# Gate rows laid out by head in DRAM, and the two triangles of a visit side by side in SBUF

**Trace summary.** One profiled execution on the slowest core, in us unless ns is written; L12 is line 12 of the kernel. 1 busy time (PEld: TensorE's weight loads), 2 busy tenths in 40 slices (PEclk: granted clock), 3 DMA queues, 4 the chain that ended last, 5 costly groups with the idle time before them and its releaser, 6 DMA issues. The chain is left out here.

```text
span 4959.1 us, 79770 instructions
## 1 busy us (share of the span) xinstructions
PE 4168.5 (84%) x27938; PEld 2779.4 (56%) x27938; DVE 2709.3 (55%) x7137; ACT 2247.7 (45%) x6159; POOL 630.6 (13%) x555
## 2 busy tenths in 40 slices
PE   5888848888889488886899999999999999978667
PEld 3545524444455265564666666666666666654344
DVE  3653346776733466676565666666666666432442
ACT  1541115565611354453555566655555656532112
POOL 0000000000000133333111111111111111111011
PEclk8879878998989688897999999999999999989779
DMA  2000010000000466666333333333333333222002
GB/s 67 1 4 26 7 35 2 2 2 2 2 22 7 89 166 167 155 156 167 79 78 77 78 73 80 80 80 80 80 80 79 79 78 79 62 72 68 12 25 79
DMA packets 596626, 318.92 MB, mean 64 GB/s; under 512 B 420176, under 2 KB 568336, under 8 KB 596240
## 3 DMA queue, kind: packets, MB, share of 16 engines
q1 hardware_dynamic: 593168, 305.53, 25.4%
q0 software_dynamic: 3072, 8.39, 0.5%
HBM read 195.94 MB, written 117.88 MB: 63 GB/s over the span
## 5 line engine op out<-in xcount | busy, mean ns | idle before, releaser
L2067 ACT ACTIVATE d_heads_VP<-d_heads_chain,d_GALL 128x128 f32<-128x128 f32 x512 | 187.8, 367 | 666.0 <-PE d_heads_chain L1969 664.5
L2213 DVE SCALAR_TENSOR_TENSOR d_heads_S<-d_heads_S,d_GALL,d_heads_chain 128x128 f32<-128x128 f32 x768 | 232.5, 344 | 439.5 <-PE d_heads_chain L1974 439.5
L1677 DVE SCALAR_TENSOR_TENSOR d_front_CY<-d_front_proj,d_CW,d_front_CY 128x511 f32<-128x511 f32 (+2 forms) x384 | 273.6, 745 | 205.3 <-ACT d_front_CY L1595 200.7
L582 ACT ACTIVATE b_heads_PR<-b_heads_sc,b_heads_NM 128x384 f32<-128x384 f32 (+3 forms) x512 | 265.6, 523 | 250.2 <-DVE b_heads_NM L647 249.9
L528 PE MATMUL b_heads_tp<-all_ident,b_heads_PR 128*128 128x128 f32 x1280 | 233.8, 304 | 79.8 <-ACT b_heads_PT L590 29.3
L1883 PE MATMUL d_heads_value<-all_XT,d_heads_WVZ 128*128 128x512 f32 x512 | 272.3, 615 | 26.6 <-DMA d_heads_WVZ<-w_d_qkvz 26.6
L1553 PE MATMUL d_front_proj<-all_XT,d_front_WKQ 128*128 128x512 f32 x512 | 258.7, 652 | 33.4 <-DMA d_front_WKQ<-w_d_qkvz 33.4
L2191 DVE SCALAR_TENSOR_TENSOR d_heads_CY<-d_heads_value,d_CW,d_heads_CY 128x511 f32<-128x511 f32 (+2 forms) x384 | 284.9, 742 | 1.8
L2146 POOL TENSOR_TENSOR d_heads_RM<-d_heads_MS,d_heads_mhalf 128x4 f32<-128x4 f32 x128 | 130.3, 1018 | 1203.7 <-DVE d_heads_MS L2226 1203.7
L1904 PE MATMUL d_heads_value<-d_heads_WVZ,all_XT 128*128 128x256 f32 x1024 | 273.2, 390 | 11.3 <-DVE d_heads_CY L2191 11.3
L528 PEld LDWEIGHTS b_heads_tp<-all_ident,b_heads_PR 128*128 128x128 f32 x1280 | 150.5, 151 | 231.9 <-ACT b_heads_PR L582 173.2
(11 more groups left out here) (316 smaller groups left out, 8978.8 us busy)
## 6 DMA issues: line engine op xcount, KB each, us to landing
d_kq<-d_front_KQ SPq DMA_DIRECT2D x64, 768.0 KB, 6.7
d_heads_KQ<-d_kq SPq DMA_DIRECT2D x64, 768.0 KB, 4.9
d_heads_GE<-d_gerows SPq DMA_DIRECT2D x128, 256.0 KB, 10.2
d_front_GR<-d_grows SPq DMA_DIRECT2D x32, 512.0 KB, 21.2
d_it<-d_front_LI SPq DMA_DIRECT2D x64, 256.0 KB, 6.1
d_l<-d_front_LI SPq DMA_DIRECT2D x64, 256.0 KB, 4.0
d_heads_ITB<-d_it SPq DMA_DIRECT2D x128, 128.0 KB, 2.7
d_heads_INV<-d_l SPq DMA_DIRECT2D x256, 32.0 KB
```

The costliest lines, as they stand in the source:

```text
L582: nc.scalar.activation(PR[p % 2][j][:, 0:width(p)], SC[p % 2][j][:, 0:width(p)], ACT.Exp, bias=NM[:, u % 2, t, slot:slot + 1], scale=-1.0 ...
L1677: stt(y, FB[2 * (i % 2) + c][:, 0:SEQ - j], CW[:, n, 3 - j:4 - j], y, ALU.mult, ALU.add).then_inc(convstep if j < 3 else convs, 1)
L2213: stt(S[:, h, :], S[:, h, :], gate(i, GEL0 + h, c), R[h][:, HD:2 * HD], ALU.mult, ALU.add).then_inc(su, 1)
```

**Timings so far.**

| what | before |
|---|---|
| median of 3 runs | 4974.28 us (4962.31 to 4982.28) |
| profiled execution, its own time | 4960.95 us |
| its span in the trace | 4959.1 us |
| TensorE busy | 4168.5 us (84%) |
| VectorE busy | 2709.3 us (55%) |
| ScalarE busy | 2247.7 us (45%) |
| GpSimd busy | 630.6 us (13%) |
| DMA packets | 596626 (420176 of them under 512 B) |
| DMA bytes | 318.92 MB |

**Reference program.**

```python
g = jnp.cumsum(g.reshape(Bq, H, nc, chunk_size), axis=-1)
decay_mask = jnp.exp(jnp.clip(g[..., :, None] - g[..., None, :], -30.0, 30.0))
decay_mask = decay_mask * jnp.tril(jnp.ones((chunk_size, chunk_size), jnp.float32))
attn = -(jnp.einsum('bhcid,bhcjd->bhcij', k_beta, k) * decay_mask)
...
g_exp = jnp.exp(jnp.clip(g, -30.0, 30.0))
...
qk = jnp.einsum('bhid,bhjd->bhij', q_c, k_c)
intra = jnp.where(mask_upper1, 0.0, qk * dm_c)
v_prime = v_c - jnp.einsum('bhld,bhde->bhle', kcd_c, state)
inter = jnp.einsum('bhld,bhde->bhle', q_c, state) * ge_c[..., None]
```

**Patch.** grows and gerows change from one row of 128 tokens per tile and head to one row of 2048 tokens per head. A tile of rows is therefore stored with four DMAs of 32 partitions each in place of one. A read of a head's rows becomes one run of 8 KB for each partition in delta_front, and of 2 KB in delta_heads, where both were runs of 512 B. The LI buffers hold first one triangle of all eight chunks and then the other, where the two alternated chunk by chunk; their stores read 2 KB from each partition where they read eight pieces of 256 B.

```diff
@@ delta_gates
+        def by_head(dst, tt):
+            return dst.rearrange("h (q t n) -> h t q n", t=TB, n=P)[:, tt]
...
             sp.wait_ge(rows, 1)
-            sp.dma_start(grows.rearrange("(q p) n -> p q n", p=P), rowsb[:, :, :]).then_inc(st, 16)
+            for tt in range(TB):
+                sp.dma_start(by_head(grows, tt), rowsb[HV * tt:HV * tt + HV, :, :]).then_inc(st, 16)
             sp.wait_ge(rows, 2)
-            sp.dma_start(gerows.rearrange("(q p) n -> p q n", p=P), rowse[:, :, :]).then_inc(st, 16)
-            sp.wait_ge(st, 48)
+            for tt in range(TB):
+                sp.dma_start(by_head(gerows, tt), rowse[HV * tt:HV * tt + HV, :, :]).then_inc(st, 16)
+            sp.wait_ge(st, 16 + 32 * TB)
@@ head_rows
-    return rows.rearrange("(t h) n -> h t n", h=HV)[2 * g + h:2 * g + h + 1, :, :].broadcast_to([n, NT, P])
+    return rows[2 * g + h:2 * g + h + 1, :].broadcast_to([n, NT * P])
@@ delta_front
-        LI = [s.sb(f"LI{r}", [P, NCH, 2, CHUNK]) for r in range(8)]
+        LI = [s.sb(f"LI{r}", [P, 2, NCH, CHUNK]) for r in range(8)]
...
-                    sp.dma_start(GR[g % 2][h * CHUNK:(h + 1) * CHUNK].rearrange("p b c n -> p (b c n)")
-                                 .rearrange("p (t n) -> p t n", n=P), head_rows(grows, g, h, CHUNK)).then_inc(gr[g % 2], 16)
+                    sp.dma_start(GR[g % 2][h * CHUNK:(h + 1) * CHUNK].rearrange("p b c n -> p (b c n)"),
+                                 head_rows(grows, g, h, CHUNK)).then_inc(gr[g % 2], 16)
...
-                    sp.dma_start(l_d[i].rearrange("p (c n) -> p c n", c=NCH), LI[i % 8][:, :, 0, :]).then_inc(lst[i % 8], 16)
+                    sp.dma_start(l_d[i].rearrange("p (c n) -> p c n", c=NCH), LI[i % 8][:, 0, :, :]).then_inc(lst[i % 8], 16)
...
-                sp.dma_start(it_d[i].rearrange("p (c n) -> p c n", c=NCH), LI[i % 8][:, :, 1, :]).then_inc(itst[i % 8], 16)
+                sp.dma_start(it_d[i].rearrange("p (c n) -> p c n", c=NCH), LI[i % 8][:, 1, :, :]).then_inc(itst[i % 8], 16)
...
-                    x = LI[(g * BATCH + b) % 8][:, :, 0, :]
+                    x = LI[(g * BATCH + b) % 8][:, 0, :, :]
...
-                    tt(LI[i % 8][:, 4 * q:4 * q + 4, :, :],
+                    tt(LI[i % 8][:, :, 4 * q:4 * q + 4, :].rearrange("p k c n -> p c k n"),
@@ delta_heads
-                    sp.dma_start(GE[i % 2][:, h, :].rearrange("p (t n) -> p t n", n=P),
-                                 head_rows(gerows, g, h, P)[:, b * TB:(b + 1) * TB, :]).then_inc(gel[i % 2], 16)
+                    sp.dma_start(GE[i % 2][:, h, :], head_rows(gerows, g, h, P)[:, b * SEQ:(b + 1) * SEQ]
+                                 ).then_inc(gel[i % 2], 16)
@@ delta_net
-    grows, gerows = (nc.dram_tensor(n, [NT * HV, P], F32, kind="Internal").ap() for n in ("d_grows", "d_gerows"))
+    grows, gerows = (nc.dram_tensor(n, [HV, NT * P], F32, kind="Internal").ap() for n in ("d_grows", "d_gerows"))
```

**After the run.** Change in run time: -3.2%.

The kernel after takes 4818.39 us (median of 4 runs, 4808.58 to 4821.82) beside 4969.46 us before (4 runs, 4962.31 to 4982.28): a ratio of 0.968 as recorded with the runs, with a 95% interval of 0.9667 to 0.9694 (the two medians, divided, give 0.9696). The profiled execution has a span of 4816.6 us, 142.5 us less than before.

What follows compares the result with a forecast made beforehand. The prediction took a DMA wait to set the pace in the delta layer's first half. Its sum was 4974 - 87 (wait) - 15 (start and end) - 8 (clock) + 2 (small stores) = 4866 us, range 4815 to 4925.

Steps and rivals of the forecast that it cites:

- the wait: First half of the delta layer: ScalarE waits for key and query stores, TensorE for ScalarE; about 87 of 101.8 us winnable.
- start and end: Where the delta layer's first half starts and ends behind the same transfers: about 15 us to be won.
- the clock: First half of the delta layer: TensorE, granted 0.88, is granted more once it no longer stops; some 8 us won.
- Why the loads and stores were slow: Stores of keys queue behind bursts in short runs; with far fewer packets, DMA engines drain a burst in under half the time.
- the small stores: Six more small stores of gate rows, counted against the gain at some 2 us.
- The second half: Second half of the delta layer: TensorE busy 958.60 of 1000 us, so shorter loads of rows gain nothing.
- The ways to less or to slower: Half the wait stays: about 4920 us; or 8 KB runs land later than 21.2 us: about 5050 us (slower: chance 0.03).

**Why the prediction was right in direction and short in size.**

The prediction was 4866 us with a range from 4815 to 4925 us; the kernel took 4818.39 us, at the lower edge of the range. The change took off 151 us (4969.46 to 4818.39) where the sum had 108. In the traced executions, which differ by 142.5 us, 87.6 us stand against its 87 for the wait, 17.6 against its 15 for start and end, and 47.0 against its 8 for the clock; 9.7 us were lost behind the front, where the sum had nothing. The other 8.5 us arise because the traced execution before (4960.95 us) was faster than the median.

**The main cause.** In the kernel before, the 16 pieces (512 B each) of a head's gate rows lay exactly 16,384 bytes apart in DRAM, and 64 partitions read them at once. The two such loads that come once in four visits crept (28% of the DMA engines busy, 43 GB/s), landed after 21.2 us in the median and held up the stores issued behind them. With nothing changed but one unused row of 512 B in each tile, so that the pieces lie 16,896 bytes apart (and the rows' own stores, issued once, cut in four for it), the kernel took 4820.37 us beside 4984.69 us for the kernel before, a ratio of 0.9659 (0.9628 to 0.9689): the whole gain of the change, with runs as short and packets as many as before.

**The wait that sets the pace: right.** It said that ScalarE waits for stores of keys and queries to leave their buffer, that TensorE's products wait for ScalarE, and that about 87 of 101.8 us of this could be won. That wait of the products is 13.5 us now, and idle time of TensorE in the front (the stage delta_front) fell by 87.6 us. That the size came out is luck in one respect: the wait went because the change also moved the pieces of a head together, which the prediction did not count, and not for the reason that it gave.

**Why the loads and stores were slow: wrong.** It said that packets fall many times over and that the DMA engines, 64% busy, would drain a burst the sooner for it. With packets as many as before (596,722 beside 596,626), but a head's pieces 768 bytes apart, the kernel took 4817.09 us beside 4978.49 us for the kernel before (ratio 0.9678). With the two triangles side by side alone, which removes over half of the packets that the change removes, it took 4948.4 us (ratio 0.9937), and together with the rows this half adds nothing measurable. The step took a mean of 64% busy as the load to be lightened; in the stretch that counted the engines were 28% busy behind two slow loads.

**The clock: right in kind, far too small.** It gave 8 us to TensorE's granted clock. Busy time in the front fell from 508.06 to 461.02 us, that is 47.0 us, with the clock from 0.87 to 0.99. This is the term that was mis-sized, and it is nearly the whole difference between 108 and 151 us. With 15 stops put back by unneeded work on ScalarE and the fast transfers kept, the kernel took 4979.67 us (ratio to the kernel before 1.0002), and the busy time rose to 514.61 us: after each of these stops TensorE resumed at 0.50, its lower level (in the kernel before, 3.78 us in place of 1.95 us for the same 16 matmuls after one stop). The prediction gave no working for its 8 us. The figures that it quoted had the size: 413.09 us of busy time at a clock of 0.88 would be 413.09 x 0.88 / 0.99 = 367 us at 0.99 if it went wholly with the clock, an estimate of 46 us in those 500.

**Start, end and the small stores: right in sum.** It gave 15 us to the start and end of the front and took off 2 us for six more stores of rows. The front began 17.6 us sooner, all of it TensorE's wait for weights that were queued behind the first loads of rows (33.4 to 15.4 us). The first load of rows is issued at 1657.4 us where it was at 1657.0 us, so the six stores cost under half a microsecond. At its end nothing was won: from the front's last triangle to the end of the kernel it is 2656.5 us before and 2666.2 us after.

**The second half: right.** The loads of rows there land after 5.3 us in place of 10.2 us, and with TensorE 96% busy its long stretch took 2006.0 us before and 2002.5 us after.

**The ways to less or to slower: not seen.** That half the wait stays did not happen (ScalarE waited 117.8 us in 500 for stores of keys and queries before, and not at all after), and loads in runs of 8 KB from one place in DRAM did not land later: they landed after 6.6 us in place of 21.2 us.

**What to carry to other kernels.**

When a queue of transfers is late, read the DMA share and the GB/s in the stretch where it is stuck and not over the stage: a low share there (28% here, beside a mean of 64%) can mean slow transfers at its head, and then the spacing of their pieces in DRAM is worth a look before their number; here an unused row between them was the whole remedy. A stop of TensorE that returns can cost its length and, on top, the matmuls that run at the lower clock after it, here 47 us on 88 us, so both belong in the sum. A transfer that hardly anything waits for may still be worth speeding up when a store that somebody waits for is issued behind it on the same queue.

**What the runs showed of the hardware that was not expected.**

- A DMA of 512 KB that reads 16 pieces of 512 B into 64 partitions landed after 21.2 us (medians throughout) with the pieces 16,384 bytes apart, after 7.4 us with 16,896 bytes, after 10.4 us with 20,480 bytes and after 7.5 us with 768 bytes. As runs of 8 KB it landed after 6.6 us.
- While such loads were under way, issuing one further DMA took SyncE 4.35 to 7.50 us around one stop, where an issue of keys and queries takes 0.45 us in the median of the kernel after.
- Removing about 115,000 of 597,000 packets moved the time by 0.6% with the slow loads in place, and not measurably without them.
